# Causal attention on one core: transposes in half-height row tiles, chunks in pairs, and four row tiles per unit clipped by ScalarE

### What is the reference?

```python
scores = jax.nn.relu(jnp.einsum('bhqd,bhkd->bhqk', q, k)) * R_hat[None]
scores = jnp.where(causal[None, None], -jnp.inf, scores)
attn = jax.nn.softmax(scores / np.sqrt(hd), axis=-1)
ctx = jnp.einsum('bhqk,bhkd->bhqd', attn, val)
```

### What does the change do?

A block of 128x128 is transposed as two halves of 64 queries, on the upper and the lower 64 partitions, into two PSUM banks; two chunks are transposed together, so that bank h holds the h-th half of the queries of eight blocks. ScalarE reads them by halves, still 128x512 at a time, and the product with the values takes both halves of a block as one moving operand of 128 columns. Per pair of chunks TensorE now does one sequence: transposes, then scores and products of the pair before, with all scores in strips of 32 columns. Slots of a long tile are cut about in the middle. The order of the scores goes by a weight per slot in place of key blocks. For the four tiles of the group q = 0, ScalarE does the clip (Relu) and the subtraction of the maximum (Identity with a bias) in two passes, and one small instruction per group negates the maxima; VectorE skips its second pass for them.

```diff
-                        slots += [(len(tiles), k, min(SLOT, (t + 1) * P - k)) for k in range(0, (t + 1) * P, SLOT)]
+                        first = (t + 2) // 2 * P if (t + 1) * P > SLOT else (t + 1) * P
+                        slots += [(len(tiles), 0, first)] + [(len(tiles), first, (t + 1) * P - first)] * (first <= t * P)
...
+        ACT_QUADS = (0,)
+        by_act = [n for n, (u, q, r) in enumerate(tiles) if q in ACT_QUADS]
...
+            relu_at, less_at = ((-5, -3, -1, 1), (3, 5, 7, 9)) if q == 0 else ((11, 13, 15, 17), (19, 21, 23, 23))
...
+            second = SECOND_WORK + (k0 + kn) // 2 if ends_tile(s) and n not in clipped_at else 0
+            pace.append(pace[-1] + SLOT_WORK + kn + second)
...
-        BATCH, LAG_P, LAG_E, LAG_F = 8, 2, 1, 4
-        LEAD, T_SHARE = 84, 0.625
+        BATCH, LAG_P, LAG_E, LAG_F = 2, 2, 0, 4
+        LEAD = 0.68 * pace[-1] / NU
...
-            while made < NS and (key_blocks[made] <= progress + LEAD or c == NC - 1) and (made < 2 or row_free(made - 2) <= c):
+            while made < NS and (pace[made] <= progress * pace[-1] / NC + LEAD or c == NC - 1) and (made < 2 or row_free(made - 2) <= c):
...
+            def relu(n):
+                u, q, r = tiles[n]
+                row = rows[q][:, r, 0:(QUAD * q + r + 1) * P]
+                act_e.wait_ge(scaled, slot_of[n] + 1)
+                nc.scalar.activation(row, row, ACT.Relu).then_inc(relu_done, 1)
+
+            def less_max(n):
...
+                nc.scalar.activation(row, row, ACT.Identity, bias=less_top[:, i // QUAD % 2, r:r + 1]).then_inc(clipped, 1)
...
             def less_max(s):
                 n, k0, kn = slots[s]
                 u, q, r = tiles[n]
+                if n in clipped_at:
+                    return
...
-                for q, r, k in blocks:
-                    at = strip(q, r) * P
-                    last = nc.tensor.transpose(bank_of("chunk", c)[:, at:at + P], rows[q][:, r, k * P:(k + 1) * P], ident[:])
-                last.then_inc(t_psum, 1)
+
+            def transposed(j):
+                for c in (2 * j, 2 * j + 1):
+                    wait_for_rows(c)
+                for h in range(2):
+                    wait_for_bank(pe, "half", (j, h))
+                last = {}
+                for c in (2 * j, 2 * j + 1):
+                    u, half, blocks = chunks[c]
+                    for q, r, k in blocks:
+                        at = (QUAD * (c % 2) + strip(q, r)) * HALF
+                        for h, own in enumerate((slice(0, HALF), slice(HALF, P))):
+                            last[h] = nc.tensor.transpose(bank_of("half", (j, h))[:, at:at + HALF], rows[q][own, r, k * P:(k + 1) * P], ident[own, own])
+                        if c % 2 and (q, r, k) == blocks[-1]:
+                            last[0].then_inc(t_psum, 1)
+                            last[1].then_inc(t_psum, 1)
...
             for c in range(NC):
-                transposed(c)
-                for s in slots_after[c]:
-                    scores(s)
+                if c % 2:
+                    transposed(c // 2)
                 for k in batch_after.get(c, ()):
+                    for s in slots_between[k]:
+                        scores(s)
                     output(k)
-                    for s in slots_between.get(k, ()):
-                        scores(s, strips=QUAD)
```

More of the change, by code:

```diff
@@ L570 @@
 NTB = 3
-NPROB = 12
+NPAIR = 6
+HALF = P // 2
 NTOP = 32
+SLOT_WORK = 75
+SECOND_WORK = 126
 def attention(nc, q_parts, k_parts, v_dram, y_dram, table, wo, ident, unit0, out):
@@ L591, in attention @@
         top = sb("row_max", [P, NTOP])
-        unused = sb("unused", [P, NTOP])
-        probs = [sb(f"probs{i}", [P, CHUNK]) for i in range(NPROB)]
+        less_top = sb("less_top", [P, 2, QUAD])
+        probs = [sb(f"probs{i}", [P, 2, CHUNK]) for i in range(NPAIR)]
         o_parts = [sb(f"o_parts{i}", [P, NQ, P]) for i in range(2)]
@@ L613, in attention @@
         t_psum, t_read = sem("t_psum"), sem("t_read")
+        negated, relu_done, clipped = sem("negated"), sem("relu_done"), sem("clipped")
         pv_done, o_done = sem("pv_done"), sem("o_done")
@@ L641, in attention @@
         ends_tile = lambda s: s + 1 == NS or slots[s + 1][0] != slots[s][0]
-        key_blocks = [0]
-        for n, k0, kn in slots:
-            key_blocks.append(key_blocks[-1] + kn // P)
+        ACT_QUADS = (0,)
+        by_act = [n for n, (u, q, r) in enumerate(tiles) if q in ACT_QUADS]
+        clipped_at = {n: i + 1 for i, n in enumerate(by_act)}
+        row_done_at = {n: i + 1 for i, n in enumerate(n for n in range(len(tiles)) if n not in clipped_at)}
+        slot_of = {n: s for s, (n, k0, kn) in enumerate(slots)}
+        relu_after, less_after = {}, {}
+        for n in by_act:
+            u, q, r = tiles[n]
+            relu_at, less_at = ((-5, -3, -1, 1), (3, 5, 7, 9)) if q == 0 else ((11, 13, 15, 17), (19, 21, 23, 23))
+            relu_after.setdefault(max(first_chunk[u] + relu_at[r], 1), []).append(n)
+            less_after.setdefault(first_chunk[u] + less_at[r], []).append(n)
+        pace = [0]
+        for s, (n, k0, kn) in enumerate(slots):
+            second = SECOND_WORK + (k0 + kn) // 2 if ends_tile(s) and n not in clipped_at else 0
+            pace.append(pace[-1] + SLOT_WORK + kn + second)
         def row_free(s):
@@ L657, in attention @@
         output_at = {k: c for c, ks in batch_after.items() for k in ks}
+        boundary = lambda c: min(x for x in batch_after if x >= min(c, NC - 1))
         evac_after, fold_after, ctx_after, proj_after = {}, {}, {}, {}
@@ L661, in attention @@
                 c = output_at[last_of_half[u, half]]
-                evac_after.setdefault(min(c + LAG_E, NC - 1), []).append((u, half))
-            fold_after.setdefault(min(c + LAG_F, NC - 1), []).append(u)
+                evac_after.setdefault(min((c + LAG_E) | 1, NC - 1), []).append((u, half))
+            fold_after.setdefault(boundary(c + LAG_F), []).append(u)
         evacs_before = {c: sum(output_at[last_of_half[u, half]] < c for u in range(NU) for half in range(2)) for c in batch_after}
@@ L668, in attention @@
                 for d in range(DT):
-                    ctx_after.setdefault(min(c + 3 + 8 * d, NC - 1), []).append((b, g, d))
+                    ctx_after.setdefault(boundary(c + 3 + 8 * d), []).append((b, g, d))
                 for half in range(2):
-                    proj_after.setdefault(min(c + 19 + 8 * half, NC - 1), []).append((b, g, half))
+                    proj_after.setdefault(boundary(c + 19 + 8 * half), []).append((b, g, half))
         made, made_at = 0, {}
@@ L676, in next_slots @@
             first = made
-            while made < NS and (key_blocks[made] <= progress + LEAD or c == NC - 1) and (made < 2 or row_free(made - 2) <= c):
+            while made < NS and (pace[made] <= progress * pace[-1] / NC + LEAD or c == NC - 1) and (made < 2 or row_free(made - 2) <= c):
                 made += 1
             return range(first, made)
-        slots_first, slots_after, slots_between = next_slots(-1, 0), {}, {}
+        slots_first, slots_between = next_slots(-1, 0), {}
         outputs = 0
         for c in range(NC):
-            slots_after[c] = next_slots(c, QUAD * (T_SHARE * (c + 1) + (1 - T_SHARE) * outputs))
             for k in batch_after.get(c, ()):
+                slots_between[k] = next_slots(c, outputs)
                 outputs += 1
-                if k % 2 and k != batch_after[c][-1]:
-                    slots_between[k] = next_slots(c, QUAD * (T_SHARE * (c + 1) + (1 - T_SHARE) * outputs))
             made_at[c] = made
@@ L699, in attention @@
         for c in range(NC):
-            ring.append(("chunk", c))
+            if c % 2:
+                ring += [("half", (c // 2, h)) for h in range(2)]
             if c < NC - 1:
@@ L793, in _ @@
                 diag = rows[q][:, r, t * P:(t + 1) * P]
-                pool.wait_ge(row_done, n + 1)
+                if n in clipped_at:
+                    pool.wait_ge(clipped, clipped_at[n])
+                else:
+                    pool.wait_ge(row_done, row_done_at[n])
                 nc.gpsimd.affine_select(out=diag, in_=diag, compare_op=ALU.is_ge, fill=MASKED, base=0,
@@ L802, in read, with exponent, negate @@
                 nc.scalar.activation(dst, src, func, scale=scale).then_inc(t_read, 1)
[L804 to L807, removed]
+            def exponent(j, h):
+                if j >= NPAIR:
+                    act_e.wait_ge(pv_done, 2 * (j - NPAIR) + 2)
+                read("half", (j, h), probs[j % NPAIR][:, h, :], bank_of("half", (j, h)), ACT.Exp, SM_SCALE)
+            def negate(n):
+                s = slot_of[n] - QUAD + 1
+                act_e.wait_ge(scaled, s + QUAD)
+                nc.scalar.activation(less_top[:, (clipped_at[n] - 1) // QUAD % 2, :], top[:, s % NTOP:s % NTOP + QUAD], ACT.Copy, scale=-1.0).then_inc(negated, 1)
+            def relu(n):
+                u, q, r = tiles[n]
```

(56 more changed lines are left out.)

### Where does the old version spend its time?

How to read it: one execution, slowest core, us unless ns; L and a number is a source line. 1 busy time by engine, 2 the same in 40 slices (tenths; PEclk the granted TensorE clock), 3 DMA queues, 4 the chain that set the end, 5 groups by cost and what they waited for, 6 DMA issues and landing times. The chain is left out here.

```text
span 3846.4 us, 91300 instructions
## 1 busy us (share of the span) xinstructions
PE 3742.8 (97%) x36049; PEld 2621.6 (68%) x36049; DVE 2786.6 (72%) x5593; ACT 1637.7 (43%) x3138; POOL 843.2 (22%) x1486
## 2 busy tenths in 40 slices
PE   7999999999999999989999999999999999999999
PEld 3555555555555555568887788888888888788887
DVE  4444444444444444189999999999999999999996
ACT  3222222222222222046555555555555556555554
POOL 1333333333333333311111111111111111111110
PEclk9999999999999999989999999999999999999999
DMA  3111110111101110232222222223222223222221
GB/s 103 33 33 33 33 33 27 33 33 33 33 27 33 33 33 21 56 107 66 66 67 63 63 60 79 78 75 97 59 72 78 72 74 93 59 73 79 78 75 39
DMA packets 111180, 221.30 MB, mean 58 GB/s; under 512 B 8160, under 2 KB 85472, under 8 KB 102624
## 3 DMA queue, kind: packets, MB, share of 16 engines
q1 hardware_dynamic: 110816, 216.19, 19.2%
HBM read 165.70 MB, written 50.47 MB: 56 GB/s over the span
## 5 line engine op out<-in xcount | busy, mean ns | idle before, releaser
L802 ACT ACTIVATE probs<-ps_attn 128x512 f32<-128x512 f32 x2176 | 1183.8, 599 | 891.0 <-PE ps_attn L941 880.6
L941 PE MATMUL ps_attn<-ident,rows 128*128 128x128 f32 x8704 | 1165.1, 275 | 0.5
L941 PEld LDWEIGHTS ps_attn<-ident,rows 128*128 128x128 f32 x8704 | 986.6, 141 | 174.1 <-issue 59.4
L872 DVE TENSOR_SCALAR rows<-rows,row_max 128x1664 f32<-128x1664 f32 (+15 forms) x1024 | 801.4, 783 | 0.0
L795 POOL TENSOR_SCALAR_AFFINE_SELECT rows<-rows 128x128 f32<-128x128 f32 x1024 | 299.9, 293 | 1838.0 <-DVE rows L872 1838.0
L441 DVE TENSOR_TENSOR act<-ps,silu_w 128x512 f32<-128x512 f32 x256 | 175.2, 689 | 641.8 <-POOL silu_w L238 641.8
L953 PE MATMUL ps_attn<-probs,vx 128*32 128x128 f32 x17408 | 596.0, 274 | 0.0
L238 POOL TENSOR_TENSOR silu_w<-silu,weightT 128x512 f32<-128x512 f32 x256 | 338.5, 1322 | 1068.0 <-ACT silu L312 1067.2
L953 PEld LDWEIGHTS ps_attn<-probs,vx 128*32 128x32 f32 x17408 | 467.4, 110 | 116.6 <-issue 70.0
L863 DVE CUSTOM_DVE_ANT_0 rows<-ps_attn,early 128x1024 f32<-128x1024 f32 (+7 forms) x512 | 504.7, 986 | 29.9 <-PE ps_attn L927 24.1
L863 DVE CUSTOM_DVE_ANT_0 rows<-ps_attn,factor 128x1024 f32<-128x1024 f32 (+7 forms) x512 | 504.4, 985 | 17.4 <-PE ps_attn L927 12.0
(11 more groups left out here) (105 smaller groups left out, 2981.0 us busy)
## 6 DMA issues: line engine op xcount, KB each, us to landing
early<-table SPq DMA_DIRECT2D x32, 1024.0 KB, 19.2
factor<-table SPq DMA_DIRECT2D x32, 1024.0 KB, 19.2
q_parts<-early SPq DMA_DIRECT2D x96, 128.0 KB
k_parts<-early SPq DMA_DIRECT2D x96, 128.0 KB
early<-q_parts SPq DMA_DIRECT2D x32, 384.0 KB
early<-k_parts SPq DMA_DIRECT2D x64, 192.0 KB
qx<-q_parts SPq DMA_DIRECT2D x32, 384.0 KB
kx<-k_parts SPq DMA_DIRECT2D x64, 192.0 KB
```

The costliest lines, as they stand in the source:

```text
L802: nc.scalar.activation(dst, src, func, scale=scale).then_inc(t_read, 1)
L872: nc.vector.tensor_scalar(row, row, 0.0, top[:, s % NTOP:s % NTOP + 1], ALU.max, ALU.subtract).then_inc(row_done, 1)
L941: last = nc.tensor.transpose(bank_of("chunk", c)[:, at:at + P], rows[q][:, r, k * P:(k + 1) * P], ident[:])
```

### How long did it take before?

| what | us |
|---|---|
| median of 3 runs | 3848.01 |
| profiled execution: time, span | 3848.17, 3846.4 |
| PE busy over the span | 3742.8 (97%) |
| DVE busy over the span | 2786.6 (72%) |
| ACT busy over the span | 1637.7 (43%) |
| L802, exponentials of 128x512, x2176 | 1183.8 (599 ns each) |
| L941, transposes of 128x128, x8704 | 1165.1 (275 ns each) |
| L941, their weight loads, x8704 | 986.6 (141 ns each) |

### Faster or slower?

New time over old: 1.0091, so slower.

The changed kernel took 3882.23 us (median of 4 runs, 3878.85 to 3888.36) against 3847.93 us before: 1.0091 times the time of before, 95% interval 1.0074 to 1.0109. It became slower by 34 us where a gain of 98 was forecast.

The account below looks back on a forecast made before the run. TensorE and VectorE were both taken as full, with VectorE setting the pace after the change; 72.1 us less per stretch, scaled by 64 / 47, gains 98 us: 3750 us, range 3688 to 3865 us.

Parts of the forecast that it names:

- The half transposes would overlap and take TensorE some 7 us per unit: Attention transposes: a pair of halves costs half a whole one, so TensorE loses some 7 of 34 us per unit.
- VectorE then sets the pace: In the attention, even a fifth of TensorE's estimated saving takes it below VectorE, whose work then bounds the time.
- VectorE loses 1.53 us per unit, 98 us in all: Second passes of q = 0 leave VectorE: 72.1 us per 1600 us, 98 us over 64 units if idling stays.
- ScalarE takes 3 to 4 us and has room: ScalarE does two passes for each clip of q = 0, perhaps 3 to 4 us per unit, with 14 free.
- The warning that scores come later behind longer phases: If scores come later behind longer phases in the attention, part of the 98 us gain is lost; no size given.
- The way to slower that was named: Weight loads of two transpose halves do not overlap: 0.15 not 0.109 us per block, about 357 us more, 4200 us.

### Why was the prediction wrong?

The main cause of the loss is the order of the score slots on TensorE that the new weights give. They count VectorE's time per slot and leave out the second pass (clip and subtraction of the maximum) of the four small tiles, the group q = 0, because ScalarE does it. With that one condition taken out of the weights, and all else as in the changed kernel, it took 3836.21 us in place of 3882.23: faster than before (3847) by 0.3% and no longer slower by 0.9%. So the order explains why the kernel became slower; it does not bring the 98 us that were forecast. The other way round, VectorE doing all passes in the changed kernel's order took 3886.18 us, against 3822.43 in the order that counts them.

**How the order costs time.** A slot is a piece of up to 1024 keys of a row tile's scores, which VectorE takes from its bank at one go; the long tiles 12 to 15 come first in a unit (one batch and head), then the small ones 0 to 3, then 8 to 11. From tile 14 on, VectorE gets 2, 0, 2, 0, 4, 2 slots per pair of chunks, in place of 2, 1, 1, 1, 3, 2. Only two slots have banks, so TensorE cannot work ahead: behind a pair without scores VectorE runs dry before tile 15 (30.2 us in 1600, 9.2 with the order put back), and behind the four small tiles before tile 8 (66.6 and 44.0 us, by the slots of 640 keys). It is the first of the two that goes with the time: with spare work of the same size given to VectorE at the place of the missing passes the wait before tile 8 shrank to 28.4 us, and the kernel still took 3883.76 us. A part of the cost is the clock: in 27 of 62 units it fell to half for one or two stretches of 3.41 us, and a unit without projection that had a fall takes 34.61 us, where one before takes 33.14: 40 us. With the order alone put back 10 such units were left; of the 49 us that the units gave back, 22 are falls that are gone and 27 are other waits. With whole transposes in the changed order there were none, so the order alone does not make the clock fall.

The section "A second HAM failure mode: psum-queue depth-cycling" of the Trainium skill's page "TensorE: Matmul & The Clock Gate" says that short pauses between groups of matmuls, made by cycling through banks, can let the clock swing between its two levels. The trace agrees in kind: waits of 0.26, 0.45 and 0.98 us stand ahead of a stretch at 0.50. But the same three waits stand in units whose clock stayed full, and with the order put back a unit still has waits of 0.21, 0.45 and 0.98 us there; what decides whether the clock falls behind them no run here shows. Some of the falls begin in, or less than 4 us behind, a stall of over 0.5 us in which TensorE waits for nothing that the profile shows: 4 of the 27, 3 of the 10 with the order put back, and all 4 of the run with the small tiles spread among the large.

**The half transposes would overlap and take TensorE some 7 us per unit.** They overlap, but TensorE lost far less. Eight blocks need 0.64 us from their first transpose to the next product, and 1.02 us as whole blocks: 6.5 us per unit over 17 pairs. With whole transposes alone put back the kernel took 4098.81 us.

The section "Theoretical Speedup" of the Trainium skill's page "TensorEngine Tiling (Array Packing)" gives up to 2x for a dimension of at most 64; the trace has 1.02 / 0.64 = 1.6 here.

But whole blocks in pairs are not what the kernel before did. From start to start, without idle time, its transposes took 15.5 us per unit, the changed kernel's 11.4 and whole ones in pairs 17.3 (units 1 to 15); and the products, two chunks at a time in place of eight, rose from 8.1 to 10.7 us (10.2 with the order put back). In all TensorE's busy time fell from 32.85 to 31.42 us per unit: 1.4 us, to about VectorE's 31.74, and not clearly below it.

**VectorE then sets the pace.** This is the step that failed, by which less work on VectorE was to be less time. TensorE fell below full, and VectorE did not become full: it idles 122.6 us of 1600, before 47.1. Two engines at 97% each were not two separate limits; they wait for each other through two slots, in fixed orders, and the time was in those waits. Taking the passes of q = 0 off VectorE changed the time by -4 us (within the spread of the runs) in one order and by +14 us in the other. Only where VectorE kept all passes, in the order that counts them, was it nearly full, busy 32.58 of 33.30 us per unit, and that kernel took 3822.43 us. Moving the larger passes of q = 1 took more off VectorE and gave 3899.89 us, in an order of its own.

**VectorE loses 1.53 us per unit, 98 us in all.** Mis-sized: its busy time fell from 32.85 to 31.74 us per unit (means over units 5 to 61), 1.11 us or 71 us in 64 units. The passes are 0.95 us of it: in the changed order VectorE was busy 32.69 us with them. A pass shown as 1.28 us begins 1.20 us ahead of its successor (3549.85 to 3551.05 us in the trace), so 0.08 us is shared; for four passes that is 0.32 of the missing 0.58 us, and the rest is open. Its idle time rose by 1.62 us per unit, 104 us: -71 + 104 = +33 us.

**ScalarE takes 3 to 4 us and has room.** It took 4.2 us per unit, and in the changed order that cost nothing to speak of: with nobody doing these passes the kernel took 3879.6 us. Whether ScalarE's passes are behind the 14 us in the other order was not tried.

**The warning that scores come later behind longer phases was right in kind**, but it was priced as a part of the 98 us. The waits took all of them and more. Two costs had no term. The half clock is one. The other are the 15 stalls, 19.1 us together, in which TensorE stands in the middle of its work and the profile shows nothing that it waits for; each ends 1.2 to 1.8 us after a load of instructions. There are none in the kernel before and none with whole transposes put back, but 30 of 34.4 us with the order alone put back and 32 of 29.5 us where VectorE keeps all passes: they come with the half transposes in either order, and eat up part of what these bring. No run changes them alone, so that the loads cause them is argued and not shown. The way to slower that was named, weight loads that do not overlap at 0.075 us for a half, a figure that stands on no row, did not occur: eight blocks would have taken 1.2 us and took 0.64.

Still open: what decides the 10 low stretches that remain when the order is put back, and why a unit without a fall then still has 0.66 us before tile 8 when ScalarE clips.

### What carries over to other kernels?

Where two engines are both almost full and hand work to each other through two buffers, do not add up busy time: ask at each hand-over which of them stands, and for how long, and expect relief of one to come back as waiting. When an instruction order is built from a cost model, a change of who does the work changes the order too; test the two apart. Spread short pieces among long ones: with the same work, putting the four small tiles between the large ones took 3806.84 us in place of 3882.23.

### What did the runs show of the hardware?

Waits of at most 0.98 us, three of them within 3.5 us, stood ahead of a stretch of 3.41 us at half the clock, in the middle of a stage where TensorE was busy 1464.64 of 1600 us. Before the change, with TensorE idle for 44.4 us of the same 1600, the clock stayed at 1.00. The sum of the waits alone does not order the number of low stretches: with the q = 1 passes on ScalarE TensorE waited 3.6 us per unit and had 4 low stretches, the changed kernel waited 2.9 us and had 27.

With half transposes the changed kernel has 51200 matmuls where the one before has 36049, and TensorE stood 15 times, for up to 2.9 us, without a wait that the profile shows, each time until 1.2 to 1.8 us after the end of a load of instructions. With whole transposes, and before the change, it never did.
